# Softmax denominators taken from the scores of the row maxima, with row sums on ScalarE, in place of products with ones

## The edit

In steps 0 to 13 the denominators no longer come from products with ones. `row_max` now computes the negated masked scores and their minimum (the negated maximum) and writes the negated scores back: units 0 to 6 into their PSUM bank (three banks now, with `dn` as the third), units 7 to 10 into `prob`. ScalarE takes exp of them once more with the row's shift as the bias and its own sum over the row (`row_sum`, 16 activations a step), VectorE inverts the 16 sums of each query, and 16 products per step (`spread_sums`) spread the inverses over the 32 rows of each head in `dn`; `normalise` becomes a copy and a product. The shift is loaded as two rows, a rounded part and its rest, so that both exponentials use the same value. The softmax scale moves from the exponential into the rotation tables of the queries. `ident_bf` becomes a strided view of the float32 identity. The last two steps keep the products with ones.

```diff
+KEPT_UNITS = 7
...
-        ident_bf = sb("ident_bf", [P, P], BF16)
+        ident_bf = ident[:].bitcast(BF16).rearrange("p (n h) -> p n h", h=2)[:, :, 1]
...
         rowmax = sb("rowmax", [P, 2, HG * TT])
-        negmax = sb("negmax", [HG * TT, P], F32R)
+        shift = sb("shift", [P, 2, HG * TT], F32R)
+        negmax = sb("negmax", [2 * HG * TT, P], F32R)
         prob = sb("prob", [P, NST, N])
+        den = sb("den", [P, HG * TT])
...
+        def by_rows(s):
+
+            return s < G * B - 2
+
+        def score_bank(s, u):
+
+            return (sp_ + [dn])[u % 3] if by_rows(s) else sp_[(NS * (s % G) + u) % 2]
+
+        def late(s):
+
+            return s - (G * B - 2)
...
-                if not (isinstance(s, int) and s == 0 and u < 2):
+                if by_rows(s) and 3 <= u < KEPT_UNITS + 3:
+                    pe.wait_ge(s_den, NS * s + u - 2)
+                elif by_rows(s):
+                    pe.wait_ge(s_max, NS * s + max(0, u - 2))
+                else:
                     pe.wait_ge(s_max, NS * s + u - 1)
-                bank = sp_[(NS * hg + u) % 2]
+                bank = score_bank(s, u)
...
-                pe.wait_ge(s_max, NS * (s + 1))
-                pe.transpose(sp_[0][0:HG * TT, 0:P], rowmax[:, hg % 2, :], ident[:]).then_inc(s_mT, 1)
+                pe.wait_ge(s_rmlo, s + 1)
+                pe.transpose(sp_[0][0:2 * HG * TT, 0:P], f(shift[:]).rearrange("p r n -> p (r n)"), ident[:]).then_inc(s_mT, 1)
...
-                q_st, k_st = q_stack[0:SHIFT_ROW + 1, hg % 2], k_stack[0:SHIFT_ROW + 1, hg % 2]
+                q_st, k_st = q_stack[0:SHIFT_ROW + 2, hg % 2], k_stack[0:SHIFT_ROW + 2, hg % 2]
                 n, step = len(ST_UNITS[v]), max(1, ST_UNITS[v][-1][2] // P)
                 pe.matmul(bank[:].rearrange("p (a n) -> p a n", n=P)[:, 0:(n - 1) * step + 1:step, :],
-                          mask_q[:, N - P:N], ident_bf[:].unsqueeze(1).to_broadcast([P, n, P]), start=True, stop=False,
+                          mask_q[:, N - P:N], ident_bf.unsqueeze(1).to_broadcast([P, n, P]), start=True, stop=False,
...
-            def attend(s, hg, units, need, first_chunk, last_chunk, sums=(False, True)):
+            def spread_sums(s):
+                pe.wait_ge(s_rd, s + 1)
+                if s > 0:
+                    pe.wait_ge(s_att, s)
+                for t in range(TT):
+                    for j in range(HG):
+                        n = j * TT + t
+                        mm = pe.matmul(dn[j * HD:(j + 1) * HD, t * P:(t + 1) * P],
+                                       den_r[:, n:n + 1].to_broadcast([P, HD]), ident[:], start=True, stop=True,
+                                       skip_group_check=True)
+                mm.then_inc(s_rb, 1)
+
+            def attend(s, hg, units, need, first_chunk, last_chunk):
...
-                for sum_only in sums:
+                for sum_only in (False,) if by_rows(s) else (False, True):
...
-                if True in sums:
-                    mm.then_inc(s_pv, 1)
+                mm.then_inc(s_pv, 1)
...
                         attend(s - 1, (hg - 1) % G, range(8, 10), 10, False, True)
+                        spread_sums(s - 1)
                     for k in range(5):
                         slot_work(b, hg, k, first, last)
                         t_scores(s, hg, 2 * k, more1)
                         t_scores(s, hg, 2 * k + 1, more1)
                         if k == 2:
-                            attend(s, hg, range(0, 4), 4, True, False, (False,))
-                    attend(s, hg, range(0, 4), 4, False, False, (True,))
+                            attend(s, hg, range(0, 4), 4, True, False)
...
-                act.activation(prob[:, v, :], tp[v % 2][:], ACT.Exp, scale=SM_SCALE).then_inc(s_exp, 1)
+                if by_rows(s) and v < NS - KEPT_UNITS:
+                    act.wait_ge(s_den, NS * s + KEPT_UNITS + v + 1)
+                act.activation(prob[:, v, :], tp[v % 2][:], ACT.Exp).then_inc(s_exp, 1)
+
+            def row_sum(s, hg, u):
+                t, heads = S_UNITS[u]
+                w = (t + 1) * P
+                act.wait_ge(s_max, NS * s + u + 1)
+                if u == 0:
+                    act.wait_ge(s_rd, s)
+                for i, j in enumerate(heads):
+                    src = prob[:, u - KEPT_UNITS, :] if u >= KEPT_UNITS else score_bank(s, u)[:, w * i:w * (i + 1)]
+                    n = j * TT + t
+                    ins = act.activation(src, src, ACT.Exp, bias=rowmax[:, hg % 2, n:n + 1], scale=-1.0,
+                                         accum_out=den[:, n:n + 1])
+                ins.then_inc(s_den, 1)
...
-                act.mul(negmax[:], sp_[0][0:HG * TT, 0:P], -1.0).then_inc(s_mneg, 1)
+                act.copy(negmax[:], sp_[0][0:2 * HG * TT, 0:P]).then_inc(s_mneg, 1)
                 act.wait_ge(s_mneg, s + 1)
-                act.dma_start(f(q_stack[SHIFT_ROW:SHIFT_ROW + 1, hg % 2, :, :]), f(negmax[:])).then_inc(s_m, 16)
+                act.dma_start(f(q_stack[SHIFT_ROW:SHIFT_ROW + 2, hg % 2, :, :]), f(negmax[:])).then_inc(s_m, 16)
...
+                    for u in range(2):
+                        row_sum(s, hg, u)
                     if more2:
                         copy_qkv(s + 2, (hg + 2) % G, 0)
+                    row_sum(s, hg, 2)
                     if not (last and hg == 3):
                         qk_hi(s + 1)
+                    for u in range(3, 5):
+                        row_sum(s, hg, u)
                     if half in (0, 1) and not first:
                         ffn_ln_apply(b - 1, 2 * half + 1)
                     if more2:
                         for t in range(1, TT - 1):
                             copy_qkv(s + 2, (hg + 2) % G, t)
+                            if t == 1:
+                                for u in range(5, KEPT_UNITS):
+                                    row_sum(s, hg, u)
                             if first and hg == 3:
                                 act.wait_ge(s_wout_ld, 16)
                                 for g in (2 * t - 2, 2 * t - 1):
                                     act.copy(wout_hi[:, g], xh[:, g]).then_inc(s_wout_hi, 1)
+                    for u in range(KEPT_UNITS, KEPT_UNITS + 2):
+                        row_sum(s, hg, u)
                     shift_row(s, hg)
                     if more2:
                         copy_qkv(s + 2, (hg + 2) % G, TT - 1)
+                    for u in range(KEPT_UNITS + 2, NS):
+                        row_sum(s, hg, u)
+                    if more2:
                         square(s + 2)
...
+                if by_rows(s) and u == KEPT_UNITS and s > 0:
+                    dve.wait_ge(s_pv, 3 * (s - 1) + 1)
                 for i, j in enumerate(heads):
-                    src = sp_[(NS * hg + u) % 2][:, w * i:w * (i + 1)]
-                    ins = dve.tensor_tensor_reduce(out=src, in0=src, in1=mask_q[:, N - w:N], scale=1.0, scalar=NEG,
-                                                   op0=ALU.add, op1=ALU.max, accum_out=m[:, j, t:t + 1])
+                    src = score_bank(s, u)[:, w * i:w * (i + 1)]
+                    dst = prob[:, u - KEPT_UNITS, :] if by_rows(s) and u >= KEPT_UNITS else src
+                    ins = dve.tensor_tensor_reduce(out=dst, in0=src, in1=mask_q[:, N - w:N], scale=-1.0, scalar=-NEG,
+                                                   op0=ALU.add, op1=ALU.min, accum_out=m[:, j, t:t + 1])
                 ins.then_inc(s_max, 1)
+                if u == NS - 1:
+                    dve.wait_ge(s_max, NS * (s + 1))
+                    if s > 0:
+                        dve.wait_ge(s_mT, s)
+                    dve.tensor_copy(shift[:, 0, :], rowmax[:, hg % 2, :]).then_inc(s_rmhi, 1)
+                    dve.wait_ge(s_rmhi, s + 1)
+                    dve.tensor_tensor(shift[:, 1, :], rowmax[:, hg % 2, :], f(shift[:, 0, :]),
+                                      ALU.subtract).then_inc(s_rmlo, 1)
+
+            def invert_sums(s):
+                dve.wait_ge(s_den, NS * (s + 1))
+                if s > 0:
+                    dve.wait_ge(s_rb, s)
+                dve.reciprocal(den_r[:], den[:]).then_inc(s_rd, 1)
 
             def normalise(s, k):
 
-                if k == 0:
+                if by_rows(s):
+                    if k == 0:
+                        dve.wait_ge(s_rb, s + 1)
+                        if s > 0:
+                            dve.wait_ge(s_att_lo, s)
+                        dve.tensor_copy(att[:], dn[:]).then_inc(s_rc, 1)
+                    elif k == 1:
+                        dve.wait_ge(s_rc, s + 1)
+                        dve.wait_ge(s_pv, 3 * (s + 1))
+                        dve.tensor_tensor(att[:], pv[:], att[:], ALU.mult).then_inc(s_att, 1)
...
                         ffn_sum(b - 1, quant[0])
+                    invert_sums(s)
                     if more2:
                         rotated(s + 2)
...
```

(54 more changed lines are left out.)

## The program it belongs to

```python
x = L0_attn_x                                            # (4, 512, 512)
x = x + attn(layernorm(x))
x = x + fp8_blocks(layernorm(x)) @ fp8_blocks(weight).T
# attn(h): q, k, v = split(h @ w_qkv), 16 heads of 32 each
#   q, k = rope(rmsnorm(q) * q_gamma), rope(rmsnorm(k) * k_gamma)
#   p = softmax(where(causal, q @ k.T / sqrt(32), -1e30))
#   return (p @ v) @ w_out
```

## The kernel as it stood

| | us |
|---|---|
| time, median of 3 runs | 529.35 (526.84 to 529.95) |
| time of the profiled execution | 529.4 |
| its span in the profile | 527.6 |
| TensorE matmuls busy | 469.1 (89%) |
| TensorE weight loads busy | 346.9 (66%) |
| VectorE busy | 392.3 (74%) |
| GpSimd busy | 278.9 (53%) |
| ScalarE busy | 223.2 (42%) |
| share of the chain that ended last: TensorE, VectorE, GpSimd, ScalarE | 60%, 18%, 8%, 4% |
| mean granted TensorE clock | 0.968 of full speed |

### Profiler output for the unedited kernel

The page is one execution under the profiler, slowest core; times in us unless marked ns, Lnnn a source line. Parts: engine busy times, 40 slices in busy tenths (PEclk is TensorE's granted clock), DMA queues, the critical chain, the costliest instruction groups (busy, mean ns, idle before and its releaser), DMA issues.

```text
span 527.6 us, 8970 instructions
## 1 busy us (share of the span) xinstructions
PE 469.1 (89%) x3210; PEld 346.9 (66%) x3210; DVE 392.3 (74%) x1020; ACT 223.2 (42%) x476; POOL 278.9 (53%) x195
## 2 busy tenths in 40 slices
PE   1983879999998999898998999898999988899976
PEld 1983748676685876667585877667586864457754
DVE  4799895668777676879875676878865688785782
ACT  2730463645635426352524427343533335254540
POOL 5086091827554655393926464492927358230372
PEclk9996798999999999999998999999999999799988
DMA  9407313431464040312473040313342040602002
GB/s 254 156 2 199 81 40 71 131 81 44 96 208 96 6 104 13 78 44 65 117 228 73 18 100 5 91 31 81 116 138 71 5 99 18 161 22 102 1 0 80
DMA packets 31900, 43.88 MB, mean 83 GB/s; under 512 B 7408, under 2 KB 12400, under 8 KB 31856
## 3 DMA queue, kind: packets, MB, share of 16 engines
q1 hardware_dynamic: 27008, 37.68, 26.9%
q10 hardware_dynamic: 4848, 5.64, 3.6%
HBM read 13.80 MB, written 4.19 MB: 34 GB/s over the span
## 4 chain that ended last, share of the span: by engine, by line
PE 60%; DVE 18%; POOL 8%; issue 7%; ACT 4%; DMA 2%; SPq 0%; ACTq 0%; POOLq 0%; DVEq 0%
PE sp L489 6%; PE gp L461 6%; PE pv L533 5%; PE gp L462 5%; PE gp L463 5%; DVE sp L1086 5%; PE dn L533 5%; PE tp L513 4%; POOL ss L1415 3%; PE tp L508 3%; PE tp L474 2%; PE gp L406 2%; PE sp L406 2%; PE gp L408 2%; PE gp L407 2%
## 5 line engine op out<-in xcount | busy, mean ns | idle before, releaser
L1086 DVE CUSTOM_DVE_ANT_0 sp<-sp,mask_q 128x128 f32<-128x128 f32 (+3 forms) x256 | 121.4, 511 | 46.8 <-PE sp L489 45.0
L830 ACT ACTIVATE prob<-tp 128x512 f32<-128x512 f32 x150 | 82.4, 601 | 70.7 <-PE tp L513 67.7
L489 PE MATMUL sp<-k_stack,q_stack 96*128 96x128 f32 (+3 forms) x256 | 78.1, 360 | 17.9 <-DVE rowmax L1086 11.1
L461 PE MATMUL gp<-wqkv_hi,hT_hi 128*128 128x384 f32 x256 | 91.5, 358 | 2.3 <-ACT v L811 2.3
L462 PE MATMUL gp<-wqkv_lo,hT_hi 128*128 128x384 f32 x256 | 87.4, 342 | 0.0
L1415 POOL TENSOR_TENSOR ss<-ss,half_neg 128x32 f32<-128x32 f32 x16 | 87.1, 5443 | 0.2
L463 PE MATMUL gp<-wqkv_hi,hT_lo 128*128 128x384 f32 x256 | 87.1, 340 | 0.0
L1425 POOL TENSOR_TENSOR rot<-qk,rope_c 128x512 f32<-128x512 f32 x32 | 40.9, 1298 | 79.7 <-ACT qk L810 78.4
L810 ACT COPY qk<-gp 128x256 f32<-128x256 f32 x64 | 23.9, 374 | 109.8 <-PE gp L463 96.2
L513 PE MATMUL tp<-q_stack,k_stack 97*128 97x384 f32 (+2 forms) x240 | 67.9, 363 | 0.0
L489 PEld LDWEIGHTS sp<-k_stack,q_stack 96*128 96x128 f32 x256 | 45.5, 198 | 32.8 <-DVE rowmax L1086 24.3
(11 more groups left out here) (220 smaller groups left out, 848.3 us busy)
## 6 DMA issues: line engine op xcount, KB each, us to landing
q_stack<-qkT_hi SPq DMA_DIRECT2D x128, 64.0 KB, 2.0
k_stack<-qkT_hi SPq DMA_DIRECT2D x112, 64.0 KB, 2.0
q_stack<-qkT_lo SPq DMA_DIRECT2D x64, 64.0 KB, 2.0
x<-in_L_attn_x SPq DMA_DIRECT2D x4, 1024.0 KB, 5.5
out<-x SPq DMA_DIRECT2D x16, 256.0 KB, 2.2
k_stack<-qkT_lo SPq DMA_DIRECT2D x56, 64.0 KB, 2.0
xh<-in_L_attn_x ACTq DMA_DIRECT2D x3, 1024.0 KB, 6.3
prob<-in_L_attn_w_qkv SPq DMA_DIRECT2D x3, 384.0 KB, 5.7
```

Of the source, the lines that this page charges most:

```text
L461: pe.matmul(dst, a_hi[:, i, :], w_hi[:, i], start=(i == 0), stop=False)
L489: mm = pe.matmul(bank[:, lo:lo + width], q_st[:, j, t * P:(t + 1) * P], k_st[:, j, 0:width], start=(i == 0), stop=True, skip_group_check=True)
L830: act.activation(prob[:, v, :], tp[v % 2][:], ACT.Exp, scale=SM_SCALE).then_inc(s_exp, 1)
L1086: ins = dve.tensor_tensor_reduce(out=src, in0=src, in1=mask_q[:, N - w:N], scale=1.0, scalar=NEG, op0=ALU.add, op1=ALU.max, accum_out=m[:, ...
```

## On the chip

Change in run time: +5.0%.

The changed kernel takes 554.53 us (median of 4 runs, 553.8 to 556.54) against 528.1 us (median of 4) of the kernel before: the ratio is 1.0504, 95% interval 1.0455 to 1.0552. It is slower by 5%, where 517 us had been forecast.

A forecast was written before the change was run, and what follows sets the result against it. TensorE, hardly ever idle, was taken to bound the kernel: 2.7 us of products out, 1.1 us of spread and 0.3 us of VectorE work in, 18 us bare, 12 us counted. Forecast 517 us, between 504 and 535.

The forecast's parts named there:

- its use of sums of work: First stage of each step: 7 to 9 us of row sums plus ScalarE's own 3.4 us just fits into 13 us.
- The estimate of ScalarE's work: Sixteen added exponentials with sums, 5,120 columns a step: 7 to 9 us, some 6.5 before the shift row goes out.
- held banks as the way to lose: Dearer sums put ScalarE 2 us behind each step, holding score banks and shift row; then 540 us; slower at all 0.18.
- 1.06 us at the step's end: Product with ones at the end of each of fourteen steps: its removal counted as a full gain of 1.06 us.
- 0.3 us behind the shift row's load: Two products of ones that hide the shift row's load, replaced by the spread: only 0.3 us gain expected there.
- 12 us as net of the split and of a margin: Whole gain over fourteen steps: 1 us a step, less a little, taken as 12 us.
- The split of the shift: Two small VectorE operations ahead of the transposed maxima in each step, priced at about 0.3 us.
- The wait for the normalised output: TensorE's 0.78 us wait before a 1.93 us product with v becomes shorter; may return 1.5 us, in few steps.

## Review

### Why the prediction was wrong

**The main cause: exponentials with row sums stand ahead of other work in ScalarE's queue.** With the sixteen of them in each step replaced by eleven short copies, and all waits kept, the kernel took 525.8 us instead of 554.5: they cost 28.7 us, more than the whole loss of 26.4 us. ScalarE does not run out of time; it is busy for 60% of the span. What counts is who stands behind the row sums. The prediction's step that failed is its use of sums of work: sixteen row sums and ScalarE's own 3.4 us "just fit" into the 13 us of the first stage, so they were priced at next to nothing, a little off the gain.

**The way through the squares.** The prediction set ScalarE's work against the length of the first stage only, and did not ask what follows it in the queue once the shift row is out. There the row sums of the last two units hold ScalarE for 1.4 us before the squares of q and k. VectorE's reduction waits for the squares, the normalisation and the sums of the linear layer stand behind that reduction, and TensorE waits for those sums. With the two row sums left out the kernel took 541.6 us. With all work kept and only the squares put ahead of them it took 542.3 us. So some 12 of the 26 us are an order of instructions, and this way of losing time stands nowhere in the prediction.

**The score banks.** The estimate of ScalarE's work was right: a row sum holds ScalarE for 0.35, 0.45, 0.56 and 0.72 us at 128, 256, 384 and 512 columns (start to start), 8.3 us a step where 7 to 9 were estimated, and it is busy for 9.95 us in a first stage of 13.60 us. But a bank comes free only when VectorE and then ScalarE have gone through it, and ScalarE has copies of its own between the units, so single banks came late while the sum still fitted. TensorE waited 15.3 us for banks held by ScalarE in the whole kernel, where it had waited 11.1 us for banks held by VectorE before (1.9 us now); with the row sums of units 0 to 8 left out it took 541.8 us, 12.7 less. The prediction named held banks as the way to lose, at 540 us, but only if row sums were dearer than assumed. They were not, and the banks were held all the same. The shift row, which it expected to be held too, was not: ScalarE's copy of it starts 0.3 us after the start of the transpose of the maxima, as before the change, in 15 of the 16 steps (0.7 us in the other). By the Trainium skill, "ScalarE: Activation LUTs", section "Rules for kernel authors", an ACTIVATE with a pointer bias takes about 0.3 us and 0.83 ns per element. An estimate from that is about 9 us for sixteen row sums of 5,120 elements per partition, near the 8.3 us that the trace shows.

**The gain on TensorE, and what the shift took from it.** Per step, 2.7 us of products with ones went out and 1.1 us of spread came in, and the spread took the 1.06 us. Of this the prediction counted 1.06 us at the step's end and 0.3 us behind the shift row's load as gained, 19 us in 14 steps, and 12 us as net of the split and of a margin. Without row sums and with one shift row, the exchange (with the rest of the change) ran in 517.3 us against 527.2, a gain of 9.9 us: half of the 19. In the two traces it is 15.3 us ahead when the first of the last two steps begins (428.5 against 443.8 us), 1.1 us a step where 1.4 were counted, and 10.8 us ahead when that step ends. So part of the shortfall is the price per step, and part is a loss of 4.5 us in that one step, told below under the clock. That 517.3 us is also the time that had been forecast is chance: it was forecast for a kernel with the row sums and the split. The Trainium skill, "TensorE: Matmul & The Clock Gate", section "Part 3: Packing small matmuls — row/col tiling", states that matmuls on different tiles of the array run at once; the trace agrees: the sixteen products of one spread stand in it as 32 records of 283 ns each on the mean, and all of them are done in 1.06 us.

The split of the shift was priced at 0.3 us a step. In the trace it takes 0.4 us, since the two operations of 0.17 us have gaps around them. Kept in, with the row sums still out, it cost 8.5 us in 16 steps together with the second row that it needs (525.8 against 517.3). It sits between the last maximum and the transpose, where nothing of the stage can go on, and it costs 0.4 us in a step without linear-layer work (27.8 against 27.4 us) and 1.0 us in one with it (29.9 against 28.9); why more there, no run shows. Priced at 0.3 us a step, under 5 us in all, it was sized at about half.

**The wait for the normalised output.** Before the change TensorE waits up to 0.78 us for the normalised output, and the product with v behind it takes 1.93 us instead of 1.06. A shorter chain on VectorE was to shorten this wait and give back up to 1.5 us. The chain became shorter, but began later, behind the late squares (issued 2.5 us after the shift row where it was 1.0 us): the wait is 1.14 us and the product takes 1.94 us. That step failed too. With the squares put ahead of the last two row sums the wait in this place is gone, and the product still takes 1.94 us, so the wait right before it was not what slowed it down.

**The clock.** The mean granted clock fell from 0.968 to 0.935, and to 0.950 without the row sums. The granted clock has two levels, 1.2 and 2.4 GHz, so these means of three spans stand for an estimated 34, 72 and 52 us at 1.2 GHz. This is why the loss is not idle time alone. The products with ones of 14 steps had kept TensorE busy for 39 us and the spreads take 16 us, so its busy time was due to fall by some 23 us; it fell by 2.3 us in the changed kernel, by 15.6 us without the row sums, and by 20.8 us without row sums and split. Between the traces with and without the row sums, 30.8 us apart, 13.3 us are busy time of TensorE for the same products and 17.5 us are idle time.

One part of the drop belongs to neither. The first of the last two steps shows it, in windows before the change, after it, without row sums, and without row sums and split (us, busy engines, then the clock ahead of the DMA share):

```profile
443.80:462.40 18.60, 14.37 (x93) 8.28 (x90) 14.13 (x47) 6.04 (x15) 6.73 (x5) 0.82 0.43 114
```

```profile
467.80:488.90 21.10, 17.62 (x98) 11.74 (x99) 13.66 (x47) 6.63 (x16) 5.75 (x5) 0.60 0.39 101
```

```profile
436.50:458.40 21.90, 18.29 (x97) 11.75 (x98) 14.14 (x47) 6.64 (x16) 6.87 (x6) 0.61 0.38 98
```

```profile
428.50:451.60 23.10, 19.15 (x97) 11.84 (x98) 13.74 (x45) 6.72 (x16) 7.38 (x6) 0.57 0.35 92
```

VectorE's load is nearly the same, yet the step takes 21.1, 21.9 and 23.1 us instead of 18.6, at a mean clock of 0.60, 0.61 and 0.57 instead of 0.82. It takes 21.0 to 23.1 us in all seven kernels with the change, so 2.4 to 4.5 us are lost here in every form of it. The clock is not the whole of that: with the row sums of units 9 and 10 left out the step has a mean clock of 0.76 and still takes 21.1 us. Before the change TensorE has 1.93 us of products with ones from 8.7 us into the step, and is back at 2.4 GHz behind them, at 10.5 us; the other kernels have nothing there, and their spread stands at 12 us or later. Without row sums it is back only after 15 us and falls again behind waits of 1.27 and 0.32 us; without row sums and split it does not come back in the step. That the missing products are what keeps the clock down is argued from the timeline; no run put work back in that step alone.

**The sum.** 528.1 us, less 9.9 for the exchange of products, plus 8.5 for the split shift, plus 28.7 for the row sums, is 555.4 us, against 554.5 measured. Each term is the difference of two neighbouring kernels in one row of four, so the sum must close but for the 0.9 us between two medians of the kernel before; that it does proves nothing more. It is a split of the loss in the order in which the parts were taken out, and another order could share it out otherwise.

### What to carry to other kernels

When work is moved to an engine that is idle half the time, do not compare its busy time with the stage; go down its queue and ask, for each piece of new work, which instruction behind it is now late and who waits for that. Here two row sums of 1.4 us together, put ahead of one operation that another engine's queue depends on, cost 12 us, and the order alone gave it back. Two tiny operations between the last result of a stage and the transpose that ends it added 0.4 us or more to each step, so price them by what stands between their neighbours and not by their durations. And a kernel that waits more can also compute more slowly: look at the busy time of work that did not change.

### What the runs showed of the hardware

A ScalarE activation with a row sum comes as two instructions: the activation and a read of the accumulator of 0.19 to 0.32 us, and the next activation starts 0.1 us after the start of that read (start to start, 128 columns take 0.35 us and 512 take 0.72 us). With a minimum into SBUF, VectorE's read of the accumulator takes 0.08 us instead of the 0.14 us with the output in PSUM.

The granted clock does not follow single waits of TensorE. Products with v that take 1.06 us at 2.4 GHz took 1.93 us behind a wait of 0.78 us in the kernel before, but also 1.94 us with no wait right before them, when the squares stood ahead of the last two row sums. They took 1.06 us right behind a wait of 1.14 us, when the row sums of units 0 to 8 were left out. So what a single wait costs in clock cannot be read off its length.
